# Edge scales from kept gathers and a repeated row, and indices staged for three blocks, in a six-phase graph network

**Profile.** How to read it: one execution, slowest core, us unless ns; L and a number is a source line. 1 busy time by engine, 2 the same in 40 slices (tenths; PEclk the granted TensorE clock), 3 DMA queues, 4 the chain that set the end, 5 groups by cost and what they waited for, 6 DMA issues and landing times.

```text
span 3897.6 us, 101940 instructions
## 1 busy us (share of the span) xinstructions
PE 3273.8 (84%) x22054; PEld 2561.2 (66%) x22103; DVE 3086.7 (79%) x12971; ACT 2656.9 (68%) x8575; POOL 2185.4 (56%) x2676
## 2 busy tenths in 40 slices
PE   7737579999789999999959999989996777757676
PEld 2225479989656666666639999868886666656565
DVE  9999969989858888888876777756675666658888
ACT  7825457777558888888866777668776777744443
POOL 3000057777634444444436666567776777757776
PEclk9979889999899999999979999989998999989999
DMA  7000045555423333333317777668887888868886
GB/s 285 0 1 0 2 132 168 164 167 164 137 87 102 99 101 98 101 98 102 98 47 227 243 242 244 223 211 270 266 274 235 259 272 266 274 211 272 266 269 221
DMA packets 363778, 672.26 MB, mean 172 GB/s; under 512 B 56258, under 2 KB 61064, under 8 KB 363640
## 3 DMA queue, kind: packets, MB, share of 16 engines
q1 hardware_dynamic: 324792, 592.45, 44.9%
q0 software_dynamic: 38848, 78.26, 8.8%
HBM read 439.08 MB, written 231.41 MB: 172 GB/s over the span
## 4 chain that ended last, share of the span: by engine, by line
PE 41%; POOL 28%; issue 19%; DVE 8%; DMA 2%; POOLq 1%; ACT 1%; DVEq 1%; ACTq 0%; SPq 0%
POOL rows_in L720 13%; POOL nrm L743 7%; POOL rs L743 5%; PE bank L900 5%; PE bank L903 5%; PE bank L800 3%; PE bank L933 3%; PE bank L931 2%; PE bank L990 2%; PE bank L961 2%; PE bank L964 2%; PE bank L962 2%; PE bank L970 2%; PE bank L967 2%; PE bank L971 2%
## 5 line engine op out<-in xcount | busy, mean ns | idle before, releaser
L900 PE MATMUL bank<-ident,arena 128*128 128x128 f32 x4704 | 629.4, 277 | 275.3 <-DVE hot L1512 151.2
L743 POOL TENSOR_TENSOR rs<-ve,powers 128x4 f32<-128x4 f32 x490 | 561.0, 1145 | 533.1 <-DVE ve L1529 530.4
L720 POOL DMA_INDIRECT rows_in<-y,idx_now x588 | 585.2, 995 | 338.9 <-POOL idx_now L712 231.7
L900 PEld LDWEIGHTS bank<-ident,arena 128*128 128x128 f32 x4704 | 525.4, 142 | 320.1 <-issue 218.3
L903 PE MATMUL bank<-hot,rows_in 128*128 128x256 f32 x2352 | 615.0, 385 | 0.0
L720 POOL DMA_INDIRECT rows_in<-x,idx_now x392 | 387.9, 990 | 169.0 <-issue 86.2
L1091 ACT ACTIVATE arena<-arena,own_c 128x128 f32<-128x128 f32 x1176 | 374.2, 389 | 142.7 <-DMA arena<-spill 141.6
L933 PE MATMUL bank<-straight,arena 128*128 128x128 f32 x3136 | 463.5, 276 | 0.0
L933 PEld LDWEIGHTS bank<-straight,arena 128*128 128x128 f32 x3136 | 430.4, 193 | 36.6 <-issue 1.6
L903 PEld LDWEIGHTS bank<-hot,rows_in 128*128 128x128 f32 x2352 | 407.5, 193 | 31.7
L1517 DVE BATCH_NORM_STATS2 bn<-arena 128x6 f32<-128x128 f32 x1960 | 422.9, 278 | 0.4
(11 more groups left out here) (327 smaller groups left out, 8091.6 us busy)
## 6 DMA issues: line engine op xcount, KB each, us to landing
arena<-spill SPq DMA_DIRECT2D x588, 256.0 KB
arena<-x SPq DMA_DIRECT2D x388, 256.0 KB
x<-arena SPq DMA_DIRECT2D x291, 256.0 KB
y<-arena SPq DMA_DIRECT2D x291, 256.0 KB
arena<-y SPq DMA_DIRECT2D x194, 256.0 KB
spill<-zeros SPq DMA_DIRECT2D x1, 24960.0 KB, 67.3
arena<-in_x_dram SPq DMA_DIRECT2D x97, 256.0 KB
h<-arena SPq DMA_DIRECT2D x97, 256.0 KB
```

The source lines that it names most:

```text
L720: pool.indirect_dma_start(rows_in[:, k.slot, h, :], None, SOURCE[ph], bass.IndirectOffsetOnAxis(ap=idx_now[:, k.slot, h:h + 1], axis=0)).t ...
L743: pool.tensor_tensor(out_[:, k.slot, :], in_[:, k.slot, :], powers[:, i, :], ALU.pow).then_inc(stage[gives], 1)
L900: nc.tensor.matmul(sub(into, a), sub(t, a), ident[:, :], start=t is rest and a == 0, stop=False, is_transpose=True, skip_group_check=True)
```

**Timings so far.**

| | before |
|---|---|
| median of 3 runs | 3896.49 us (3895.99 to 3898.52) |
| profiled execution, its span | 3899.35 us, 3897.6 us |
| busy: PE, VectorE, ScalarE, GpSimd | 3273.8, 3086.7, 2656.9, 2185.4 us |
| DMA, mean over the span | 672.26 MB, 172 GB/s |
| chain that ended last: PE, GpSimd, issue, VectorE | 41%, 28%, 19%, 8% |
| granted TensorE clock, mean | 0.956 |

**Task.**

```python
x = layernorm(x + L0(x))       # relu(x@Wl + bl + (segment_sum(x[nbr], tgt)/deg)@Wr + br), each row over its norm
x = layernorm(x + L1(x))       # GRU cell on msg = segment_sum(x[src]@W_msg.T + b_msg, dst) + mean(x)
x = layernorm(x + L2(x))       # x@w_self.T + (segment_sum(x[src], dst)/deg)@w_neigh.T + biases
x = layernorm(x + L3(x))       # three times:
#   h = x@W;  out = segment_sum(h[src]*dis[src]*dis[dst], dst) + b;  the first two: /norm, + prev, gelu
```

**Modification.** The spread product goes from all phases. In L0 the one-hot takes the scale from a row of 512 values, which SyncE loads for each block, repeated over the 128 partitions, from a table in HBM written once (`inv_rows`). For L2 and the convolutions each edge's two scales are gathered in L1 by two more small indirect DMAs a block from another table (`scale_rows`, 8 bytes a node) and kept for each slot in `slot_scale`. The index staging copies three blocks at once, in every third step, ahead of that step's gather.

```diff
             def stage_indices(ph, k):
-                after(pool, "turned", ph, k.back(R))
-                pool.tensor_copy(idx_now[:, k.slot, :], gidx[:, edge_list(ph), bass.ds(k.b * HALF, HALF)]
-                                 ).then_inc(s_idx_now, 1)
+                for n in range(S):
+                    j = k.back(-n)
+                    if j.exists() and (ph != L0 or (not isinstance(j.b, int) or j.turn > 0)):
+                        pool.wait_ge(landed[j.slot], j.turn * (16 * HALF) + 16 * HALF * ph * uses(j.slot))
+                        if ph == L1 and (not isinstance(j.b, int) or j.turn > 0):
+                            pool.wait_ge(scale_landed[j.slot], j.turn * (16 * HALF))
+                n = len([n for n in range(S) if k.back(-n).exists()])
+                now = bass.ds(k.b * HALF, n * HALF)
+                if ph == L1:
+                    pool.tensor_copy(idx_now[:, :, k.slot:k.slot + n, :], gidx[:, 1:3, now].rearrange("p i (n h) -> p i n h", h=HALF)
+                                     ).then_inc(s_idx_now, 1)
+                else:
+                    pool.tensor_copy(idx_now[:, 0, k.slot:k.slot + n, :], gidx[:, edge_list(ph), now].rearrange("p (n h) -> p n h", h=HALF)
+                                     ).then_inc(s_idx_now, 1)
             def gather(ph, k):
-                pool.wait_ge(s_idx_now, k.b + (ph * NB + 1))
+                after(pool, "turned", ph, k.back(R))
+                if ph == L1:
+                    after(pool, "slot_scale", ph, k.back(R))
+                pool.wait_ge(s_idx_now, staged(ph, k))
...
+                if ph == L1:
+                    for h in range(HALF):
+                        pool.indirect_dma_start(scale_in[:, k.slot, h, :], None, scale_rows,
+                                                bass.IndirectOffsetOnAxis(ap=idx_now[:, 1, k.slot, h:h + 1], axis=0)
+                                                ).then_inc(scale_landed[k.slot], 16)
+            def keep_scales(k):
+                pool.wait_ge(scale_landed[k.slot], (k.turn + 1) * (16 * HALF))
+                pool.tensor_copy(slot_scale[:, bass.ds(k.b * HALF, HALF), :], scale_in[:, k.slot, :, :]
+                                 ).then_inc(stage["slot_scale"], 1)
             def dense_gru(k):                      # GpSimd
...
+                if k.slot % S == 0 and k.back(-S).exists():
+                    stage_indices(L1, k.back(-S))
                 if k.back(-2).exists():
                     gather(L1, k.back(-2))
                 if k.back(6).exists():
                     power(L1, k.back(6), rs_1, ve_1, 0, "var_eps1", "rstd1")
-                if k.back(-3).exists():
-                    stage_indices(L1, k.back(-3))
+                if k.back(3).exists():
+                    keep_scales(k.back(3))
-            def spread(ph, k):                     # TensorE
-                after(pe, "hot", ph, k.back(1))
-                for a in range(A):
-                    for t in range(3):
-                        last = nc.tensor.matmul(sub(bank[7], a), SCALE3[ph][:, t, bass.ds(k.b * A + a, 1)].to_broadcast([P, P]),
-                                                ident_b[:, :], start=t == 0, stop=t == 2)
-                last.then_inc(stage["spread"], 1)
             def one_hot(ph, k):                    # VectorE
                 after(dve, "turned", ph, k.back(S))
-                if ph in SPREAD:
-                    after(dve, "spread", ph, k)
+                if ph == L0:
+                    dve.wait_ge(row_loaded[k.s3], 16 * seen(k))
...
+                    if ph == L0:
                         last = V.scalar_tensor_tensor(out=to, in0=place_row[:, :], scalar=node,
+                                                      in1=inv_now[:, k.s3, h * WIDE:(h + 1) * WIDE], op0=ALU.is_equal, op1=ALU.mult)
...
                     else:
-                        last = V.tensor_scalar(to, place_row[:, :], node, edge_dis[:, at_], ALU.is_equal, ALU.mult)
+                        last = V.tensor_scalar(to, place_row[:, :], node, slot_scale[:, at_, 0 if ph == L2 else 1],
+                                               ALU.is_equal, ALU.mult)
+            def load_inverses(k):                  # SyncE, L0
+                after(sp, "hot", L0, k.back(S))
+                sp.dma_start(inv_now[:, k.s3, :], inv_rows[0:1, bass.ds(k.b * BLK, BLK)].to_broadcast([P, BLK])
+                             ).then_inc(row_loaded[k.s3], 16)
```

More of the change, by code:

```diff
@@ L55 @@
 STAGES = {
-    "spread": (L0, L2, CV1),
+    "slot_scale": (L1,),
     "hot": tuple(range(6)),
@@ L109 @@
 NORMED = (L0, L1, L2, CV3)
-SPREAD = (L0, L2, CV1)
 FINAL = {L0: 6, L1: 9, L2: 5, CV1: 6, CV2: 6, CV3: 5}
@@ L145, in build @@
         spill = table("spill", ROWS)
+        scale_rows = nc.dram_tensor("scale_rows", [P * COLS, 2], F32, kind="Internal").ap()
+        inv_rows = nc.dram_tensor("inv_rows", [1, ROWS], F32, kind="Internal").ap()
         degrees = nc.dram_tensor("degrees", [2, ROWS], BF16, kind="Internal").ap()
@@ L206, in build @@
         SCALE = {L0: inv_s, L2: inv_d, CV1: dis, CV2: dis, CV3: dis}
[L207 to L214, removed]
+        scales = sb("scales", [P, COLS, 2])
+        gidx = sb("gidx", [P, 3, NBK], I32)
         place = sb("place", [P, 2, NBK])
-        edge_dis = sb("edge_dis", [P, NBK])
+        slot_scale = sb("slot_scale", [P, NBK, 2])
+        scale_in = sb("scale_in", [P, R, HALF, 2])
         ends = sb("ends", [P, 2, KP], I32)
@@ L238, in build @@
         total = cand[:, 0, :]
+        inv_out = extra[:, 5, :]
+        inv_now = update
         deg_low, deg_high, deg_i, deg_out = extra[:, 0, 0:COLS], extra[:, 1, 0:COLS], extra[:, 2, 0:COLS].bitcast(I32), extra[:, 3:5, 0:BLK // 2]
@@ L283, in build @@
         put = sb("put", [P, HR, 2, 2, P], F16)
-        idx_now = sb("idx_now", [P, R, HALF], I32)
+        idx_now = sb("idx_now", [P, 2, R, HALF], I32)
         rows_in = sb("rows_in", [P, R, HALF, D])
@@ L332, in build @@
         stored = [sem(f"stored{i}") for i in range(R)]
+        scale_landed = [sem(f"scale_landed{i}") for i in range(R)]
+        row_loaded = [sem(f"row_loaded{i}") for i in range(S)]
         landed = [sem(f"landed{i}") for i in range(R)]
@@ L337, in build @@
          s_rank_in, s_ranked, s_put, s_counted, s_flags, s_flags_turned, s_over_n, s_nodes, s_sqrt, s_lists, s_ready,
-         s_biases, s_own_keys, s_mean_mm, s_deg_parts, s_deg_turned, s_deg_out, s_deg_stored, s_deg_ones, s_msg_bias, s_mean, s_gate_mm, s_gate_c, s_pass_done, s_idx_now, s_alone) = (sem(n) for n in (
+         s_biases, s_own_keys, s_mean_mm, s_deg_parts, s_deg_turned, s_deg_out, s_deg_stored, s_deg_ones, s_msg_bias, s_mean, s_gate_mm, s_gate_c, s_pass_done, s_idx_now, s_scales_stored, s_inv_turned, s_inv_out, s_inv_stored, s_alone) = (sem(n) for n in (
              "edges_loaded", "weights_loaded", "zero_tile", "spill_zeroed", "constants", "dve_step", "pool_step",
@@ L343, in build @@
              "square_roots", "lists_ready", "scales_ready", "biases", "own_keys", "mean_product", "degree_parts", "degrees_turned", "degrees_out", "degrees_stored", "degree_ones", "message_bias", "mean_column", "gate_product",
-             "gate_constants", "pass_done", "indices_staged", "wait_alone"))
+             "gate_constants", "pass_done", "indices_staged", "scales_stored", "inverses_turned", "inverses_out", "inverses_stored", "wait_alone"))
         over_staged, over_parts, over_step, over_turned, over_matched, over_scaled, over_ready, over_looked, over_summed, over_out = (
@@ L506, in load_own @@
                     sp.dma_start(extra[0:n, k.slot, :], rows_of(SELF[ph], k)).then_inc(loaded[k.slot], 16)
+            def load_inverses(k):
+                after(sp, "hot", L0, k.back(S))
+                alone(sp)
+                sp.dma_start(inv_now[:, k.s3, :], inv_rows[0:1, bass.ds(k.b * BLK, BLK)].to_broadcast([P, BLK])
+                             ).then_inc(row_loaded[k.s3], 16)
             def load_spill(ph, k):
@@ L544, in dense @@
                         sp.wait_ge(stored[slot], stores_before(ph, slot))
+                if ph == L0:
+                    sp.wait_ge(s_inv_out, 1)
+                    sp.dma_start(inv_rows[0, :].rearrange("(c p l) -> p c l", c=A, l=P),
+                                 inv_out[0:NB, :].rearrange("p (c l) -> p c l", c=A)).then_inc(s_inv_stored, 16)
                 lead = 2 if ph == L1 else 1
@@ L548, in dense @@
                 if ph == L0:
+                    sp.dma_start(scale_rows.rearrange("(p c) t -> p (c t)", p=P), scales[:, :, :].rearrange("p c t -> p (c t)")
+                                 ).then_inc(s_scales_stored, 16)
                     sp.wait_ge(s_deg_out, 1)
@@ L557, in dense @@
                     load_degrees(Blk(0, 0, 0))
+                if ph == L0:
+                    sp.wait_ge(s_inv_stored, 16)
+                    sp.wait_ge(s_msg_bias, 1)
+                    for n in range(2):
+                        load_inverses(Blk(n, n, 0))
```

(51 more changed lines are left out.)

**Forecast.** GpSimd was taken to bound layer 1 and the convolutions, PE layer 3 and, busy 0.99, the GRU. Savings of 44, 55 and 108 us less 10 lost, preparation even, sum to 197: 3700 us, range 3630 to 3790.

**Effect.** Run time went down by 8.1%.

The changed kernel takes 3581.02 us (median of 4 runs, 3579.66 to 3581.99) against 3896.24 us (4 runs, 3895.27 to 3898.52): a ratio of 0.919, 95% interval 0.9179 to 0.9201, 315 us faster. The forecast had 197 us and a range whose lower end was 3630.

A forecast was written before the change was run, and what follows sets the result against it.

The forecast's parts named there:

- who paces which phase: All but the GRU: GpSimd sets the convolutions' 4.37 us a block and 5.47 of layer 1's 5.51; PE is layer 3's.
- layer 1 stops at VectorE: Layer 1: VectorE, busy 0.91 of the time, stops the gain at about 5.05 us a block, 44 us saved.
- layer 3 and the GRU: Layer 3 loses the spread, falls to about 4.3 us a block, saving 55 us; GRU's added gathers, mostly hidden, lose 10.
- the feared case: GRU: four gathers delay VectorE's power 2.6 us a block, convolutions stay; 255 us lost against 99 saved, 4050 us; slower 0.03.
- the convolutions' 36 us each: Three convolutions: blocks fall from 4.37 to 4.0 us, saving 36 us each, 108 us together.
- what GpSimd saves: Index staging: 0.4 us of issue left in place of 0.82, two copies in three gone; about 0.4 us a block.
- the floor: Convolutions: DMA, busy 0.85 already, puts a floor near 3.7 us a block.

**Why the forecast had the direction and the place right and the size too small.**

**The main cause.** In the kernel before, GpSimd set the pace in layer 1 (phase L0) and in the three convolutions (CV1 to CV3), and in every block there it stood 0.82 us between its own small index copy and the gather that needed it. Staging three blocks ahead takes that wait out of every block. With only the staging changed the kernel took 3643.57 us: 252.5 of the 315 us. With a copy for every block kept, and only made one step earlier, it took 3660.11, so 236 of the 252.5 us belong to the wait and 16.5 to the copies saved. With everything else of the change, and the fresh copy put back, it took 3847.53. The Trainium skill, in "Perfetto Trace Analysis", section "GPSIMD Engine Instruction", has the order behind this: an instruction that writes ends, in the profile, when SBUF acknowledges its last bytes, and its semaphore is seen only after that. The trace agrees, since the 0.82 us lie after the copy's reported end; the page has no number for them, and no run here splits them into parts.

**Right: who paces which phase.** The forecast summed GpSimd's rows to the whole block in the convolutions and in layer 1, and put layer 3 (phase L2) down to PE. The runs bear out each: the staging alone moved the convolutions from about 4.38 to 3.6 or 3.7 us a block and layer 1 from 5.50 to 4.95, and left layer 3 at 4.9; the scales alone moved layer 3 and nothing else.

**Right: layer 1 stops at VectorE.** The forecast was 5.05 us a block in place of 5.51, or 44 us; measured were 5.02 and 41.6, with VectorE busy 411.61 of 420 us. The repeated row loaded in place of the spread product gained nothing there: with the staging alone, and the spread product kept, layer 1 was at 4.95.

**Nearly right: layer 3 and the GRU.** Layer 3 was to fall to 4.3 us a block for 55 us; it fell to 4.18 for 64, with PE still busy 370 of 370 us. Here the two halves need each other: without the spread but with the fresh copy, GpSimd holds it at 4.42 (50.8 us off); without the copy's wait but with the spread, PE holds it at 4.9 (nothing off). That is why the halves' 252.5 and 48.6 make 315 and not 301. The GRU was to lose 10 us to two more gathers a block; it lost 1.4. GpSimd had room there, as its largest wait shows. Rows of the waits view (engine, line, waited for: total us, times, longest), first of the kernel before from 1100 to 2000 us, then of the one after from 1060 to 1960 us:

```profile
POOL rs L743 <- DVE ve L1529: 427.6, 186, 22.2
```

```profile
POOL rs L801 <- DVE ve L1577: 169.4, 102, 3.6
```

The new gathers ran in time that GpSimd had spent waiting for VectorE, and the power came soon enough all the same. So the feared case, a power held back by 2.6 us in every GRU block, did not come. (The forecast's 9.80 us for a GRU block, counted from GpSimd's records, was too long: some records are missing, and GpSimd's power for one norm starts at 1504.38 and again at 1513.65, 9.27 us later. The sum did not use it.)

**Wrong: the convolutions' 36 us each; they gave 73, 76 and 61.** The forecast let a block of a convolution fall from 4.37 to 4.0 us; the first two fell to 3.60 and the third to 3.74. This is 102 of the 118 us by which the forecast fell short. The mechanism was right and its size too small, in what GpSimd saves and in the floor set under it.

First, what GpSimd saves in a block. The forecast took 0.4 us of the 0.82 to be left, counted two copies in three as gone, and called both together about 0.4 us. Its own terms come to more: 0.82 - 0.4 = 0.42, and two thirds of a 0.17 us copy another 0.11, together 0.53. And the gap that is left measured 0.19, not 0.4. With it the terms add up: 0.82 - 0.19 = 0.63, with the copies 0.74, and 4.37 - 0.74 = 3.63 us; measured 3.60. The kernel before showed this gap already, in its GRU phase, where the copy is made well ahead of its gather (start us, us, instruction, idle before):

```profile
1500.72 0.17 POOL L712 COPY idx_now<-gidx 128x2 int32 x1
1504.38 1.01 POOL L743 TENSOR_TENSOR rs<-ve,powers 128x4 f32<-128x4 f32 x1 [3.48 <-DVE ve L1529]
1505.57 1.03 POOL L720 DMA_INDIRECT rows_in<-x,idx_now  x1 [0.18 <-issue]
```

Second, the floor. DMA's busy share of 0.85 times 4.37 us was taken for 3.7 us of work that a block's transfers need, so even with the right gap the forecast would have stopped at 3.7. But the share is not a fixed amount of work: after the change the same bytes show 0.97 of 3.60 us, which is 3.49, and with GpSimd's power replaced by a product 1.01 of 3.27 us, at 359 GB/s. Nor did the bytes set the pace at 3.60 us: with 256 KB a block left out of the second convolution its block stayed at 3.59, while a shorter GpSimd brought the first to 3.27, where ScalarE was busy 0.98 of the time. The Trainium skill, in "DMA: Bandwidth & Descriptors", section "Specifications", gives about 358 GB/s as the HBM limit of one core, half of a stack's rate for each of two cores. By that figure a block's 1152 KB (four transfers of 256 KB and two gathers of 64 KB) need an estimated 3.29 us. No run here shows it as a limit: this kernel runs on one core, and at 359 GB/s ScalarE was full as well.

The third convolution stopped at 3.74 us for a reason that the forecast did not have: VectorE is busy 316.48 of 320 us there, 0.99. With three blocks staged at once and with one copy a block made a step earlier it took 3.72 and 3.70 us, so GpSimd's copies no longer counted. That VectorE now paces it is read from these rows; no run shortened VectorE there.

**What to carry to other kernels.**

When one engine's rows in a timeline add up to the whole block, look for a wait on its own last instruction: making the small thing it waits for one step earlier was worth 236 us here, with no instruction removed. Before you estimate what is left of such a wait, look for the same pair of instructions elsewhere in the trace without it: the GRU showed 0.18 us, where 0.4 was assumed. Take no floor for a block from DMA's busy share times its time; the rate of a phase that another engine paces (268 GB/s before, 326 and 359 later, for the same bytes) is none either. A run with fewer bytes tells whether they set the pace. And ask in each phase which engine comes next: VectorE did in layer 1 and, by its busy time, in the third convolution. Two changes in one phase may need each other (the fresh copy and the spread product in layer 3), so run each alone before crediting either.

**What the runs showed of the hardware.**

- On GpSimd an indirect gather that waits for a copy made just before by the same engine starts 0.82 us (0.92 in one row) after that copy's end; in the rows shown, one that needs only an older copy starts 0.17 to 0.19 us after the instruction before it, and the second of two gathers 0.30 or 0.31 us after the first.
- On GpSimd the norm's power of 128x4 numbers took 1.05 us in the convolutions, a product of the same shape in its place 0.20 us.
- DMA's busy share in convolutions that move the same 1152 KB a block was 0.85 of 4.37 us, 0.97 of 3.60 us and 1.01 of 3.27 us: 3.71, 3.49 and 3.30 us. The busy time shrank with the block.
- A gather of 8 bytes for each of 128 edges cost GpSimd about as much (1.006 us in the mean, in the GRU after the change) as one of 512 bytes (0.993 us, in the GRU and layer 3).
